# Two expert stages that visit only the chosen experts: tokens sorted into 128-slot blocks by indexed transfers, computed block by block, and gathered back

**Profiler page.** The page is one execution under the profiler, slowest core; times in us unless marked ns, Lnnn a source line. Parts: engine busy times, 40 slices in busy tenths (PEclk is TensorE's granted clock), DMA queues, the critical chain, the costliest instruction groups (busy, mean ns, idle before and its releaser), DMA issues.

```text
span 1112.9 us, 32346 instructions
## 1 busy us (share of the span) xinstructions
PE 1025.5 (92%) x11048; PEld 672.1 (60%) x11048; DVE 1027.1 (92%) x1705; ACT 713.1 (64%) x1271; POOL 846.8 (76%) x745
## 2 busy tenths in 40 slices
PE   4789998878999999999999999999999898999998
PEld 2556775634565555555565555556556695777766
DVE  8899998967999999999999999999999779999988
ACT  5554445446877777786877778677777555565543
POOL 6699995865786867777786777768778525999978
PEclk9899999999999999999999999999999999999999
DMA  9100000000000000000000000000000000000010
GB/s 248 25 4 1 0 0 1 2 1 1 2 2 1 0 0 0 0 0 0 1 1 1 0 0 0 0 0 0 0 0 1 2 2 4 1 1 0 0 29 11
DMA packets 12471, 9.48 MB, mean 9 GB/s; under 512 B 1368, under 2 KB 11008, under 8 KB 12416
## 3 DMA queue, kind: packets, MB, share of 16 engines
q1 hardware_dynamic: 12416, 8.73, 2.9%
HBM read 7.68 MB, written 1.05 MB: 8 GB/s over the span
## 4 chain that ended last, share of the span: by engine, by line
PE 40%; issue 23%; DVE 18%; POOL 13%; ACT 4%; POOLq 1%; DMA 0%; DVEq 0%; ACTq 0%
POOL work L365 12%; PE bank L837 7%; PE bank L838 7%; PE bank L852 7%; PE duo L821 6%; PE bank L854 4%; PE bank L821 3%; DVE work L1203 2%; ACT work L547 2%; DVE work L1178 2%; DVE work L1159 2%; DVE tilemax L1168 2%; DVE plow L1203 2%; DVE work L1068 2%; PE bank L902 1%
## 5 line engine op out<-in xcount | busy, mean ns | idle before, releaser
L365 POOL TENSOR_TENSOR work<-work 128x512 f16<-128x512 f32 x256 | 337.6, 1354 | 58.6 <-DVE work L1068 58.6
L413 POOL TENSOR_TENSOR work<-work 128x512 f16<-128x512 f32 x221 | 238.3, 1091 | 125.5 <-ACT work L575 125.4
L1068 DVE CAST work<-work 128x512 f16<-128x512 f32 x256 | 248.9, 1030 | 2.3 <-ACT work L480 1.0
L480 ACT ACTIVATE work<-bank,b1c 128x512 f32<-128x512 f32 x256 | 162.6, 689 | 113.1 <-PE bank L616 112.9
L1168 DVE TENSOR_REDUCE tilemax<-duo 128x1 f32<-128x512 f32 x320 | 206.6, 675 | 10.1 <-PE duo L821 10.1
L575 ACT ACTIVATE work<-bank 128x512 f32<-128x512 f32 x256 | 152.1, 594 | 96.5 <-PE bank L838 94.9
L837 PE MATMUL bank<-work 128*128 128x512 f16 x512 | 194.6, 380 | 14.9 <-DVE work L1178 13.9
L614 PE MATMUL bank<-w2h,work 128*128 (+1 forms) x1024 | 180.2, 221 | 28.2 <-POOL work L365 20.6
L838 PE MATMUL bank<-work 128*128 128x512 f16 x512 | 194.0, 379 | 0.0
L616 PE MATMUL bank<-w2h,work 128*128 (+1 forms) x1024 | 179.5, 220 | 0.0
L615 PE MATMUL bank<-w2l,work 128*128 (+1 forms) x1024 | 179.5, 220 | 0.0
(11 more groups left out here) (193 smaller groups left out, 2419.2 us busy)
## 6 DMA issues: line engine op xcount, KB each, us to landing
heads<-ffn_w SPq DMA_DIRECT2D x8, 512.0 KB, 7.8
x<-attn_z SPq DMA_DIRECT2D x4, 256.0 KB, 3.4
y<-x SPq DMA_DIRECT2D x4, 256.0 KB, 2.6
heads<-attn_fcq_w SPq DMA_DIRECT2D x2, 256.0 KB, 5.2
heads<-attn_fck_w SPq DMA_DIRECT2D x2, 256.0 KB, 5.8
heads<-attn_fcv_w SPq DMA_DIRECT2D x2, 256.0 KB, 6.5
heads<-attn_fco_w SPq DMA_DIRECT2D x1, 512.0 KB, 8.5
heads<-ffn_b SPq DMA_DIRECT2D x32, 4.0 KB
```

The lines of the kernel that those rows point to most:

```text
L365: pool.tensor_tensor(hl[q][f], g32[q][f], hh[q][f], ALU.subtract).then_inc(hl_done, 1)
L413: pool.tensor_tensor(plow[s % RING], prob[s % RING], hi, ALU.subtract).then_inc(plow_pool, 1)
L1068: dve.tensor_copy(hh[q][f], g32[q][f]).then_inc(hh_done, 1)
```

**Old kernel.**

| | before |
|---|---|
| measured time, median of 3 | 1113.3 us |
| span of the profiled execution | 1112.9 us |
| TensorE busy | 1025.5 us (92%) |
| VectorE busy | 1027.1 us (92%) |
| ScalarE busy | 713.1 us (64%) |
| GpSimd busy | 846.8 us (76%) |
| moved by DMA | 9.48 MB, nearly all in the first 30 us |

**Reference program.**

```python
def _L0_ffn_ref(x, gate_w, w1, b1, w2, b2):
    ...
    logits = xf @ gate_w
    top_w, top_idx = jax.lax.top_k(logits, TOP_K)
    top_w = jax.nn.softmax(top_w.astype(jnp.float32), axis=-1).astype(x.dtype)
    combine = jnp.zeros((t, e), x.dtype).at[jnp.arange(t)[:, None], top_idx].add(top_w)
    h = jax.nn.gelu(jnp.einsum('td,edf->tef', xf, w1) + b1, approximate=False)
    y = jnp.einsum('tef,efd->ted', h, w2) + b2
    out = jnp.einsum('ted,te->td', y, combine)
    return out.reshape(b, s, d)
x = L0_attn_z
x = x + 0.5 * _L0_ffn_ref(_layernorm(x, axis=-1), ...)
x = x + _L0_attn_ref(_layernorm(x, axis=-1), ...)
x = x + 0.5 * _L0_ffn_ref(_layernorm(x, axis=-1), ...)
```

**Modification.** Each expert stage works in two parts of 8 token tiles (1024 tokens). The router of a part runs first. From its choices TensorE counts, with matmuls by a triangle and by ones, how many earlier tokens chose the same expert; VectorE turns the counts into a slot for each of a token's two choices, every expert beginning at a multiple of 128 slots, and into the expert of each block. At most 16 + 7 = 23 blocks of 128 slots are needed for a part, and all 23 are always computed. GpSimd writes the normalised rows to their slots in HBM with 16 indexed transfers per part (scatter); SyncE loads the blocks back, in groups of four; TensorE turns them; then each block is one expert on 128 slots, with the weights' column read into a TensorE register. Biases are rows that enter by a matmul. ScalarE now writes the GELU twice, in fp16 and in fp32, and VectorE makes the low half. Results go to HBM, and 16 indexed transfers per part (gather) bring both of each token's rows back, which VectorE adds to x. The gather of a part begins when all its results are stored. At the start, both sorted arrays are filled with zeros from SBUF (12 transfers of 256 KB). The second stage has the same order: router and slots of both parts, two scatters, the blocks of part 0 and of part 1, two gathers, the sums.

```diff
+    PARTS = 2
+    PT = NT // PARTS
+    PICKS = 2
+    NB = PT * PICKS + E - 1
+    GB = 4
+    NG = (NB + GB - 1) // GB
+    SLOTS = NG * GB * P
+    ORDERED = NB + GB
...
+    sorted_in = [nc.dram_tensor(f"sorted_in{i}", (SLOTS, D), F32).ap() for i in range(PARTS)]
+    sorted_out = [nc.dram_tensor(f"sorted_out{i}", (NB * P, D), F32).ap() for i in range(2 * PARTS)]
...
-            load_x(2)
-            load_x(3)
-            for c in range(1, 4):
-                load_w1(c)
+            load_w1(0)
+            load_w1(1)
+            sp.wait_ge(brow_zeroed, 1)
+            for i in range(PARTS):
+                for c in range(NG):
+                    sp.dma_start(sorted_in[i][c * GB * P:(c + 1) * GB * P, :].rearrange("(b p) d -> p b d", p=P),
+                                 zeros[:, :].rearrange("p (b d) -> p b d", d=D)).then_inc(sorted_zeroed[i], 16)
+                if i == 0:
+                    load_x(2)
+                    load_x(3)
+                    load_w1(2)
+                    load_w1(3)
+            sp.wait_ge(brow_split, 2)
+            sp.dma_start(bias_rows.rearrange("r k p -> k r p"), brow_hl[:, :, :]).then_inc(brow_out, 16)
+            sp.wait_ge(brow_out, 16)
+            sp.dma_start(brow[0:2, :].rearrange("r (k p) -> r k p", p=P), bias_rows[:, 0:E * FB, :]).then_inc(brow_in, 16)
...
+            def load_blocks(i):
+
+                part = i % PARTS
+                sp.wait_ge(scattered[i], 16 * PT * PICKS)
+                if i == 0:
+                    sp.wait_ge(w1l_ready, 4)
+                if i == 1:
+                    sp.wait_ge(w2l_ready, 4)
+                if i == PARTS:
+                    sp.wait_ge(o_turned, 2 * NT)
+                for g in range(NG):
+                    n = min(GB, NB - g * GB)
+                    rows_of = sorted_in[part][g * GB * P:(g * GB + n) * P, :]
+                    sp.dma_start(xb[part][:, g * GB:g * GB + n, :],
+                                 rows_of.rearrange("(b p) d -> p b d", p=P)).then_inc(xb_in[g], 16)
+
+            def store_y(i, g):
+
+                n = min(GB, NB - g * GB)
+                sp.wait_ge(y_copied, NG * i + g + 1)
+                sp.dma_start(sorted_out[i][g * GB * P:(g * GB + n) * P, :].rearrange("(b p) d -> p b d", p=P),
+                             ysb[(NG * i + g) % 3][:, 0:n * D].rearrange("p (b d) -> p b d", d=D)).then_inc(y_stored[(NG * i + g) % 3], 16)
+
             for k in range(2):
-                sp.wait_ge(b2_zeroed, k + 1)
-                for n in range(NT):
-                    sp.dma_start(b2diag[n * E:(n + 1) * E, n * D:(n + 1) * D], b2).then_inc(b2_in, 16)
-
-            sp.wait_ge(b2_added, 2 * TG)
-            sp.wait_ge(y_added, 2 * UNITS - E)
+                load_blocks(PARTS * k)
+                for part in range(PARTS):
+                    for g in range(NG):
+                        if part == 0 and g == 3:
+                            load_blocks(PARTS * k + 1)
+                        store_y(PARTS * k + part, g)
...
+            def scatter(i):
+
+                part = i % PARTS
+                pool.wait_ge(slot_ready, i + 1)
+                if i < PARTS:
+                    pool.wait_ge(sorted_zeroed[part], 16 * NG)
+                for t in range(PT):
+                    for r in range(PICKS):
+                        pool.indirect_dma_start(
+                            out=sorted_in[part], out_offset=bass.IndirectOffsetOnAxis(ap=slot[:, i, r, t:t + 1], axis=0),
+                            in_=xnorm(i // PARTS * 2, part * PT + t), in_offset=None).then_inc(scattered[i], 16)
+
+            def gather(i):
+
+                part = i % PARTS
+                for r in range(3):
+                    pool.wait_ge(y_stored[r], 16 * NG // 3 * (i + 1))
+                if i < PARTS:
+                    pool.wait_ge(al_ready, 4)
+                for t in range(PT):
+                    for r in range(PICKS):
+                        pool.indirect_dma_start(
+                            out=yback[part][:, t, r, :], out_offset=None, in_=sorted_out[i],
+                            in_offset=bass.IndirectOffsetOnAxis(ap=slot[:, i, r, t:t + 1], axis=0)).then_inc(y_back[part][t], 16)
...
-            moe(0)
-
-            pool.wait_ge(y_done, UNITS)
+            scatter(0)
+            w1_low(2)
+            w1_low(3)
+            scatter(1)
+            gather(0)
+            gather(1)
...
+            def gelus(i, b):
+
+                n = NB * i + b
+                act.wait_ge(hid_done, n + 1)
+                wait(act, y_done, n - 2)
+                act.activation(hh[n % 3], bank[n % 3], ACT.Gelu).then_inc(hh_done, 1)
+                wait(act, hl_done, n - 1)
+                act.activation(g32[n % 2], bank[n % 3], ACT.Gelu).then_inc(gelu_done, 1)
...
+            def count(i):
+
+                part = i % PARTS
+                pe.wait_ge(chosen_ready, i + 1)
+                c = chosen[:, part * PT:(part + 1) * PT, :]
+                dst = bank[4][:, 0:(PT + 1) * E]
+                pe.matmul(dst[:, 0:PT * E], before16[:, :], c.rearrange("p n e -> p (n e)"), start=True, stop=False,
+                          skip_group_check=True)
+                for n in range(PT):
+                    rest = PT - n
+                    last = pe.matmul(dst[:, (n + 1) * E:(PT + 1) * E].rearrange("p (n e) -> p n e", e=E), ones16[:, :],
+                                     c[:, n:n + 1, :].to_broadcast([P, rest, E]), start=False, stop=(n == PT - 1),
+                                     skip_group_check=True)
+                last.then_inc(counted, 1)
+
+            def turn_blocks(i, g):
+
+                part = i % PARTS
+                n = min(GB, NB - g * GB)
+                pe.wait_ge(xb_in[g], 16 * (i + 1))
+                wait(pe, xbl_ready, NG * i + g - 1)
+                for b in range(n):
+                    last = pe.transpose(bank[5 + g % 2][:, b * P:(b + 1) * P], xb[part][:, g * GB + b, :], ident[:, :])
+                last.then_inc(xb_turned, 1)
+
+            def hidden(i, b):
+
+                n = NB * i + b
+                g, j = divmod(b, GB)
+                col = pe.value_load(wcol[0:1, i, b:b + 1], min_val=0, max_val=(E - 1) * F)
+                if j == 0:
+                    pe.wait_ge(xbl_ready, NG * i + g + 1)
+                wait(pe, gelu_done, n - 2)
+                s = slice(j * P, (j + 1) * P)
+                for f in range(FB):
+                    c = ds(col + f * P, P)
+                    dst = bank[n % 3][:, f * P:(f + 1) * P]
+                    pe.matmul(dst, brow[:, c], pick_b1[:, :], start=(f == 0), stop=False, skip_group_check=True)
+                    mm3(dst, w1h[:, c], w1l[:, c], xbh[g % 2][:, s], xbl[g % 2][:, s], start=False,
+                        inc=hid_done if f == FB - 1 else None)
+                return col
+
+            def down(i, b, col):
+
+                n = NB * i + b
+                g, j = divmod(b, GB)
+                if j == 0:
+                    wait(pe, y_copied, NG * i + g - 1)
+                dst = bank[3 + (NG * i + g) % 2][:, j * P:(j + 1) * P]
+                pe.wait_ge(hh_done, n + 1)
+                pe.matmul(dst, pick_b2[:, :], brow[:, ds(col, D)], start=(j == 0), stop=False, skip_group_check=True)
+                for f in range(FB):
+                    s, c = slice(f * P, (f + 1) * P), ds(col + f * D, D)
+                    pe.matmul(dst, hh[n % 3][:, s], w2h[:, c], start=False, stop=False, skip_group_check=True)
+                    pe.matmul(dst, hh[n % 3][:, s], w2l[:, c], start=False, stop=False, skip_group_check=True)
+                pe.wait_ge(hl_done, n + 1)
+                for f in range(FB):
+                    s, c = slice(f * P, (f + 1) * P), ds(col + f * D, D)
+                    last = pe.matmul(dst, hl[n % 3][:, s], w2h[:, c], start=False, stop=(f == FB - 1),
+                                     skip_group_check=True)
+                last.then_inc(y_done, 1)
+
+            def blocks(i):
+
+                if i == 0:
+                    pe.wait_ge(w1l_ready, 4)
+                    pe.wait_ge(brow_in, 16 * 2)
+                pe.wait_ge(wcol_ready, i + 1)
+                if i % PARTS == 0:
+                    pe.wait_ge(xl_ready, 2 * TG * (i // PARTS) + TG)
+                turn_blocks(i, 0)
+                turn_blocks(i, 1)
+                cols = {}
+                for b in range(NB + 2):
+                    if b < NB:
+                        cols[b] = hidden(i, b)
+                        g = b // GB + 2
+                        if b % GB == 0 and g < NG:
+                            turn_blocks(i, g)
+                    if b >= 2:
+                        if i == 0 and b == 2:
+                            pe.wait_ge(w2l_ready, 4)
+                        down(i, b - 2, cols[b - 2])
...
+            logits(0)
+            count(0)
+            turn_ln(0, 2)
+            turn_ln(0, 3)
+            logits(1)
+            count(1)
+            blocks(0)
```

(260 more changed lines are left out.)

303 lines of the change are left out of this document (88 added, 215 removed).

**Estimate beforehand.** The prediction took GpSimd's subtraction as ending last in a dense stage of 185 us; 2.3 us blocks save 158 us over two stages, work around them adds 110 us: 1113 - 158 + 110 = 1065 us, 8 in 10 between 1020 and 1120.

**Outcome.** Run time went up by 4.6%.

The changed kernel takes 1163.4 us (median of four runs, 1162.4 to 1165.3) against 1113.1 us: ratio 1.0457, 95% interval [1.0435, 1.048]. The forecast was 1065 us, between 1020 and 1120.

The account below looks back on a forecast made before the run.

Parts of the forecast that it names:

- I estimate 2.3 us for a block: Expert stage, sorted form: each 128-slot block takes 2.3 us, 106 us a stage, 79 us less than the dense 185.
- The sorting: Around the blocks of each expert stage: scatter, gather, router, slots, store, load and landing add 55 us, 110 us in all.
- 1.35 us at the least: GpSimd's indexed transfers: each takes between 1.35 and 2.6 us if they don't overlap; 1.35 us was used.
- The allowance of 55 us a stage: Each expert stage, around the blocks: 43 us for first scatter and last gather, plus router, slots, store, load and landing.
- the 43 us allowed for them: Each expert stage: first scatter and last gather, 16 indexed transfers each at 1.35 us, take 43 us.
- the forecast expected a part of it to be hidden: First stage: zero fills and weight loads hide part of the 55 us, but delay the blocks by about as much.
- The rival named for a slower outcome: GpSimd's indexed transfers issue at 2.6 us, adding 80 us, giving 1145 us; slower by over 0.2% had chance 0.16.
- GpSimd's subtraction paced the dense stage: Dense expert stage: GpSimd's 128 subtractions at 1354 ns end last, one every 1.41 to 1.47 us, about 185 us.

**Why the prediction was wrong.**

**The main cause.** A block has only 29 matmuls of 128 columns, and 21 of them need an address that TensorE's own instruction stream first computes in a register, after reading the block's column from memory. That stream, not the arithmetic, sets the pace: a block takes 3.22 us where its matmuls need 1.62 us. With the columns fixed when the program is built, and everything else the same, the kernel took 1028.9 us instead of 1163.4 us, ratio 0.9236 [0.9214, 0.9257] to the kernel before; in the second stage the 46 blocks fell from 152 to 85 us, and the sorting before and the gathering behind them kept their times. The 134.5 us are 2.7 times the 50 us by which the change lost.

**The step that failed: "I estimate 2.3 us for a block".** The forecast was 1065 us. It counted 1.65 us for a block's 29 matmuls and added 0.65 us, for which it had no row, for short chains and a read. So it took 46 x 2.3 = 106 us of blocks per stage; they took 152 us in the second stage and 153 us in the first, about 93 us more for the two, against a miss of 98 us. The start-to-start time of 0.055 us was read from matmuls with fixed addresses at the end of the kernel before, and it holds for these too; what was missing is a term for the instructions between them. With the columns fixed a block fell to 1.62 us, 1.8 us with the turning of its rows, so the chains took at most a small part of the margin. Measured, the computed addresses cost 0.85 us a block (78 us: the kernel that computes them but reads nothing took 1107.3 us) and the read with the two instructions behind it 0.61 us (the other 56 us). The split is that of this order of taking them away; the kernel without the read also starts its columns at other places than multiples of 128, and what that costs was not tried.

**Why the dense kernel did not pay for it.** Its loops also computed addresses in registers, but one weight column served 12 matmuls of the second product or three of 512 columns in the first; in the sorted form an address serves one or two matmuls of 128 columns. Between 945 and 1055 us the trace of the kernel before has 366 register instructions for the addresses of 1239 matmuls, 0.3 for each, against 21 for 29 in a block, 0.7. Its matmuls by w2 at 1000 us, inside a loop, start 0.055 us apart. That this ratio is the reason is read from the traces; no run tried it.

**The two costs do not stand alone.** The read cost 0.61 us a block beside computed addresses and 0.08 us beside fixed ones (1036.0 us, one run, against 1028.9 us). The traces show why. In the changed kernel the read starts 0.75 us (median) ahead of the next block's first matmul, and only the last four matmuls, 0.22 us, still run beside it; 0.55 us pass from the last matmul's start to the next one's, in place of 0.055 us. With fixed addresses it starts 0.98 us (median) ahead, with some 17 matmuls still to run, and the next block follows without a gap. Once the stream is itself the pace, everything in it adds. The Trainium skill's page DMA: Bandwidth & Descriptors, section Latency and other measured facts, gives a `tensor_load` a floor of about 600 ns. This case's trace does not agree: 92 of them took 295 to 494 ns, with a median of 301 ns, and the 0.61 us is the cost of the read together with the instructions behind it (151 and 18 ns) and the waits between them.

**The sorting: the mechanism was right, its size near.** An indexed transfer was put at 1.35 us at the least, and one starts every 1.25 to 1.27 us on GpSimd, one after the other. The allowance of 55 us a stage for everything around the blocks came out at 36 + 33 = 69 us in the second. Of that, scatter and gather took 22 + 20 us, as much as the 43 us allowed for them; the router, the slots, and store, load, landing and sums took 27 us where 12 us were left. That term was too small by 14 us in this stage. One plain transfer for each 16 indexed ones took 44 us off the kernel (1119.1 us), not enough to make it faster than before; in the first stage the scatter lies beside zero fills and weight preparation and is mostly hidden (the first block moved by 3.8 us alone), while the forecast expected a part of it to be hidden.

**The rival named for a slower outcome was the wrong one.** It was indexed transfers at 2.6 us each, for 1145 us. They were a little faster than assumed, 1.25 to 1.27 us; the time came out slower by the blocks.

**What was right.** The work did fall: 256 subtractions of 1354 ns on GpSimd became 92 of 693 ns on VectorE, and with the columns fixed the kernel is 84 us faster than the one before (1028.9 against 1113.4 us, run beside it). That kernel multiplies most blocks by another expert's weights, so it shows what the change would gain if addresses were free, and not a time that a right kernel reached here. That GpSimd's subtraction paced the dense stage was read from the rows; no run tried it.

**What to carry to other kernels.**

When work is cut into small pieces whose addresses are known only at run time, count the register instructions between matmuls as a term of their own: here each block paid 1.46 us (134.5 us / 92) for them and the read, on 1.62 us of matmuls. An address held in a register was free, so compute one once and use it for many matmuls; or, what was not tried here, use it for longer ones. An engine that is shown as busy may still be waiting for its own instructions: compare the start-to-start times of its operations with those of the same operations where they are dense.

**What the runs showed that was not expected.**

- TensorE's granted clock was 0.54 in the sorting, where the engine was busy for 7 of 37 us, and 0.53 in the tail, where it did nothing, near the lower of its two levels (1.2 GHz); in the blocks at 1000 us it was 1.00. In the changed kernel the first matmuls of the second stage's blocks start 0.107 us apart (979.46, 979.57), those of later ones 0.055 us where no address stands between (1006.54, 1006.60). The Trainium skill's page TensorE: Matmul & The Clock Gate, section Wait — 56ns, not 53.3ns?, has 106.7 and 55.6 ns for the two levels, and the trace agrees. At the lower level the matmuls from 979.25 to 979.67 start 0.10 to 0.11 us apart whether or not an address stands between them: there the computed addresses show no cost.
- VectorE subtracts a 128x512 tile in 693 ns in the blocks, where GpSimd took 1354 ns in the kernel before.
- Addresses held in registers cost nothing that shows: 1029.3 us in one run against 1028.9 us with fixed addresses.
